# A message's three terms in two words per element: one graph layer on one core of Trainium2

## The chip, the cores and the metric

The kernel runs on one core of a Trainium2 chip. The core has a matrix engine (TensorE, PE in the rows; its weight loads are PEld), a vector engine (VectorE, DVE), a scalar engine (ScalarE, ACT), GpSimd (POOL) and a queue engine that issues DMAs (SyncE, SP). They run side by side and wait for each other through semaphores. The metric is the device time of one execution in microseconds (us), the median of several runs. One further execution was taken with the hardware profiler; all rows below are from it.

## The reference

One layer of a graph network over 2500 nodes and 82500 edges, 256 features, all in float32:

```python
h = jnp.maximum(_layernorm(x, axis=-1), 0.0)
e = relu(edge_attr @ We1 + be1) @ We2 + be2          # 82500 x 256 -> 512 -> 256
msg = relu(h[src] + e)                               # one message per edge
out_h = segment_sum(msg, dst, num_segments=2500)     # edges come sorted by dst
out = x + relu(((1 + eps) * h + out_h) @ Wn1 + bn1) @ Wn2 + bn2
```

Nearly all of the work is the edge network and the sum of its messages by node.

## The kernel before, in words

**Blocks.** The edges are cut into 162 blocks of 512 (`EB`), the last one of 132 that is handled as two sets of 128. A block goes through these steps, each engine running its own program:

- The block's features are loaded (SP), transposed by VectorE (`TR`, L699) into `eT`, and split into a rounded part `eT_hi` (ScalarE, L558) and the rest `eT_lo` (VectorE, `E_LO`, L707).
- `M1` (L430 to L432): 24 matmuls of 512 columns give the hidden layer in PSUM, three products (hi*hi, lo*hi, hi*lo) for each of 4 x 2 tiles.
- `HIDDEN` (ScalarE, L567 and L571) applies bias and relu, `HID_LO` (VectorE, L724) forms the rest `hid_lo`.
- `M2` (L445 to L447): 48 matmuls of 256 columns give the edge term in the PSUM banks `psM`.
- `MSG` (VectorE, L732) adds the gathered rows `hg` of `h` (GpSimd's indirect DMAs, L368) to `psM` and writes `pre`, in two halves q = 0 and 1.
- `MSG_HI` (ScalarE, L578) writes relu of `pre` into `msg`, again in two halves.
- `MSG_REST` (VectorE, L743) splits the message into three terms that sum to it exactly enough in bf16: the first term is the top 16 bits of the float32 message, the second the top 16 bits of what is left, the third the top 16 bits of what is left then. The top 16 bits of a float32 word are read as a bf16 through a view of the same memory, so the first subtraction reads the message and its own top half, and the second reads the result and its top half. The second waits for the first through `mmid_done`.
- `SEL` (VectorE, L774) makes a 0/1 matrix `sel` of 512 edges by 32 nodes.
- `AGG` (L458): 16 matmuls in bf16 sum the messages by node: for each of the 4 sets of 128 edges, four matmuls with 32 weight columns each, one on each quarter of the array (`tile_position`), stream a quarter of the features, 64 features x 3 terms = 192 columns, into one bank `psA`.
- `ADD` (VectorE, L778 and L787) adds the three terms up (`sum_pieces`) and adds the sums to the node table `acc`.

**Order.** PE's loop is M1(b), AGG(b-2), M2(b-1). VectorE's is TR(b+1), HID_LO(b), ADD(b-2), E_LO(b+1), SEL(b-1), MSG(b-1) with MSG_REST(b-1) at its end, and ScalarE's is HIDDEN(b), E_HI(b+1), MSG_HI(b-1). All tiles that pass from one engine to another are doubled by the block's parity (`par`). After the blocks, the node network runs over 20 tiles of nodes with the same M1 and M2.

**What the change touches.** The tile `msg` is four sets x three words x 256 features of float32 for each partition; word plane c holds term c's float32 value, and `msg_top` is the view of its upper halves, so that the matmul's moving operand reads every second bf16 (a step of 4 bytes), 64 of them from each of three planes. `MSG_HI` writes plane 0 without gaps, `MSG_REST` reads plane c and writes plane c + 1 without gaps, and `psA` has the term as its outer and the feature as its inner dimension, which `sum_pieces` reads across.

Of the kernel before, what the change touches and what calls it, by code (L numbers as in the profile page):

```python
# [38 lines left out]
ALU = mybir.AluOpType  # L39
ACT = mybir.ActivationFunctionType  # L40
AX = mybir.AxisListType
# [3 lines left out]
BF16 = mybir.dt.bfloat16  # L45

P = 128
NODES = 2500
EDGES = 82500
F = 256  # L50
HID = 512
EB = 512
J = EB // P
# [6 lines left out]
JL = -(-LEFT // P)  # L60
# [4 lines left out]
FQ = F // (P // Q)  # L65
PIECES = 3
# [9 lines left out]
def gnn_program(nc, x, src, dst, edge, We1, be1, We2, be2, Wn1, bn1, Wn2, bn2, eps, out):  # L76
    assert SKIP * SL == JL * P - LEFT and WIN % J == 0 and BLOCKS % 2 == 0 and JL <= 2 and BLOCKS > P and EB == 4 * P
    ctx = ExitStack()
    with ctx:
        def sb(name, shape, dt=F32):  # L80
            return ctx.enter_context(nc.sbuf_tensor(name, shape, dt))

        def bank(name, shape):
            return ctx.enter_context(nc.psum_tensor(name, shape, F32))

        def sem(name):
            return ctx.enter_context(nc.semaphore(name))
# [28 lines left out]
        hg = [sb(f"hg{i}", [P, J, F]) for i in range(2)]  # L116
        pre = [sb(f"pre{q}", [P, 2, F]) for q in range(2)]

        msg = [sb(f"msg{i}", [P, J, PIECES, F]) for i in range(2)]
        msg_top = [m[:, :, :, :].bitcast(BF16)[:, :, :, 1::2] for m in msg]  # L120
        sel = [sb(f"sel{i}", [P, J, Q], BF16) for i in range(2)]
        sel_x = sb("sel_x", [P, J, Q], BF16)
        node_id = sb("node_id", [P, P])
# [4 lines left out]
        summed = sb("summed", [P, FQ])  # L128
# [33 lines left out]
        psT = [bank(f"psT{k}", [P, EB]) for k in range(KF)]  # L162
        psH = [bank(f"psH{i}", [P, EB]) for i in range(3)]
        psM = [bank(f"psM{q}", [P, 2, F]) for q in range(2)]
        psA = bank("psA", [P, PIECES, FQ])
        H_BANK = [0, 1, 2, 0]
        src_banks = [psM[q][:, :, :].rearrange("p a b -> p (a b)") for q in range(2)]
        dst_banks = [psT[k][:, :] for k in range(KF)]
# [46 lines left out]
        mhi_done = sem("mhi_done")  # L215
        mmid_done = sem("mmid_done")
        mlo_done = sem("mlo_done")
# [187 lines left out]
        def _(pe):  # L405
# [48 lines left out]
            def sum_window(par, s, sets):  # L454

                for j in range(sets):
                    for t in range(P // Q):
                        last = nc.tensor.matmul(psA[t * Q:(t + 1) * Q, :, :], s[:, j, :],  # L458
                                                msg_top[par][:, j, :, t * FQ:(t + 1) * FQ],
                                                start=(j == 0), stop=(j == sets - 1), tile_position=(0, t * Q))  # L460
                return last

            def AGG(b, par, first=False, sets=J):
                more = pe.value_load(win_row[0:1, bass.ds(4 * b + 1, 1)], min_val=0, max_val=NW - 1)
                before = pe.snap(extra, min_val=0, max_val=BLOCKS * NW)
                pe.wait_ge(mlo_done, 2 * b + 2)
                pe.wait_ge(sel_done, b + 1)

                if not first:
                    pe.wait_ge(added, b)  # L470
                    pe.wait_ge(addedx, before + 1)
                sum_window(par, sel[par], sets).then_inc(agg_done, 1)
                return before, more

            def AGGX(b, par, state, sets=J):

                before, more = state
                with pe.If(more > 0):
                    with pe.Fori(1, more + 1) as w:
                        pe.wait_ge(added, b + 1)  # L480
                        pe.wait_ge(selx_done, before + w)
                        pe.wait_ge(addedx, before + w)
                        sum_window(par, sel_x, sets).then_inc(aggx_done, 1)
                pe.reg_add(extra, extra, more)
# [16 lines left out]
            with pe.Fori(0, LOOP) as i:  # L501
                for u in range(2):
                    b = 2 * i + 3 + u
# [4 lines left out]
            b = BLOCKS - 1  # L508
# [10 lines left out]
            for g in range(GROUPS + 1):  # L519
                b = BLOCKS + g  # L520
# [9 lines left out]
        def _(act):  # L530
# [23 lines left out]
            def E_HI(b, par, first=False):  # L554
                act.wait_ge(tr_done, b + 1)
                if not first:
                    act.wait_ge(m1_done, 4 * b - 4)
                nc.scalar.copy(eT_hi[par][:, :, :], eT[:, :, :]).then_inc(ehi_done, 1)  # L558
# [15 lines left out]
            def MSG_HI(b, par):  # L574

                for q in range(2):
                    act.wait_ge(pre_done, 2 * b + q + 1)
                    nc.scalar.activation(msg[par][:, 2 * q:2 * q + 2, 0, :], pre[q][:, :, :], ACT.Relu  # L578
                                         ).then_inc(mhi_done, 1)

            def RELU(g):
# [48 lines left out]
            for g in range(3):  # L630
                ACC_INIT(g)
            HIDDEN(2, 0, "e")
            MSG_HI(0, 0)
            E_HI(3, 1)
            for g in range(3, GROUPS):
                ACC_INIT(g)
            MSG_HI(1, 1)

            with act.Fori(0, LOOP) as i:
                for u in range(2):  # L640
                    b = 2 * i + 3 + u
                    HIDDEN(b, 1 - u, "e")
                    E_HI(b + 1, u)
                    MSG_HI(b - 1, u)
            b = BLOCKS - 2
# [8 lines left out]
            MSG_HI(b, 0)  # L654

            act.wait_ge(pre_done, 2 * BLOCKS)
            nc.scalar.activation(msg[1][:, 0:JL, 0, :], pre[0][:, 0:JL, :], ACT.Relu).then_inc(mhi_done, 2)
            E_HI(BLOCKS, 0)
            for g in range(GROUPS):
                if g + 1 < GROUPS:  # L660
# [5 lines left out]
        def _(dve):  # L666
# [60 lines left out]
            def MSG(b, half, par):  # L727
                for q in range(2):
                    dve.wait_ge(m2_done, 4 * b + 2 * q + 2)
                    if q == 0:  # L730
                        dve.wait_ge(gathered[par], 16 * J * half + 16 * J)
                    nc.vector.tensor_tensor(pre[q][:, :, :], psM[q][:, :, :], hg[par][:, 2 * q:2 * q + 2, :],  # L732
                                            ALU.add).then_inc(pre_done, 1)
                dve.wait_ge(mhi_done, 2 * b + 2)
                MSG_REST(b, par, J)

            def MSG_REST(b, par, sets):

                m, top = msg[par], msg_top[par]
                for c, done in ((0, mmid_done), (1, mlo_done)):  # L740
                    if c == 1:
                        dve.wait_ge(mmid_done, 2 * b + 2)
                    nc.vector.tensor_tensor(m[:, 0:sets, c + 1, :], m[:, 0:sets, c, :], top[:, 0:sets, c, :],  # L743
                                            ALU.subtract).then_inc(done, 2)

            extra = dve.alloc_register("dve_further_windows")
            dve.reg_mov(extra, 0)
# [27 lines left out]

            def sum_pieces():

                return nc.vector.tensor_reduce(summed[:, :], psA[:, :, :].rearrange("p c f -> p f c"), AX.X, ALU.add)  # L778

            def ADD(b, w):  # L780
                w_first, _ = w
                w_next = window_at(w_first, 1, NW)
                dve.wait_ge(agg_done, b + 1)
                sum_pieces().then_inc(sum_done, 1)
                dve.wait_ge(sum_done, b + 1)
                for w, mask in ((w_first, in_first), (w_next, in_next)):
                    last = nc.vector.scalar_tensor_tensor(window(w), summed[:, :], mask[:, bass.ds(b, 1)], window(w),  # L787
                                                          ALU.mult, ALU.add)
                last.then_inc(added, 1)

            def ADDX(b, w):

                w_first, more = w
                with dve.If(more > 0):
                    before = dve.snap(extra, min_val=0, max_val=BLOCKS * NW)

                    def select(k):

                        nc.vector.scalar_tensor_tensor(sel_x[:, :, :], ids, first_id[:, bass.ds(k, 1)], wanted(b),
                                                       ALU.add, ALU.is_equal).then_inc(selx_done, 1)  # L800

                    select(1)
                    with dve.Fori(1, more + 1) as k:
                        dve.wait_ge(aggx_done, before + k)
                        sum_pieces().then_inc(sumx_done, 1)
                        dve.wait_ge(sumx_done, before + k)
                        w = window_at(w_first, k)
                        nc.vector.tensor_tensor(window(w), summed[:, :], window(w), ALU.add).then_inc(addedx, 1)
                        with dve.If(more > k):

                            select(k + 1)
                dve.reg_add(extra, extra, more)
# [54 lines left out]
            for g in range(DVE_GROUPS):  # L867

                dve.wait_ge(z_done, GROUPS - DVE_GROUPS + g + 1)
                c = slice(g * J, (g + 1) * J)  # L870
# [59 lines left out]
            b = BLOCKS - 1  # L930
# [10 lines left out]
            for g in range(GROUPS):  # L941
                c = slice(g * S, (g + 1) * S)
# [9 lines left out]
                                    ).then_inc(pre_done, 2)  # L952
            dve.wait_ge(mhi_done, 2 * b + 2)
            MSG_REST(b, 1, JL)
            ADD(b - 1, next_w)
            ADDX(b - 1, next_w)
# [10 lines left out]
            for g in range(GROUPS + 1):  # L967
                b = BLOCKS + g
# [43 lines left out]
```

## Time and profile before

| what | value |
|---|---|
| median of 3 runs | 2052.66 us (2051.59 to 2053.08) |
| the profiled execution's own time | 2054.36 us |
| its span, first to last instruction | 2052.5 us |
| granted TensorE clock, mean | 0.991 |
| PE busy | 2001.4 us |
| DVE busy | 1636.1 us |
| ACT busy | 1220.3 us |
| POOL busy | 849.3 us |

Busy time is that of an engine's instructions laid over each other. The profiled execution's time is 1.86 us longer than its span. Times in the rows that follow are from the span's start.

### The profile page before, as it was taken

What the parts mean: (1) busy time and instruction counts of PE and PEld (TensorE: products, weight loads), DVE (VectorE), ACT (ScalarE), POOL (GpSimd) and SP (SyncE); (2) the same over time, 40 slices, a digit from 0 to 9 for tenths busy, and PEclk for the clock granted to TensorE, in tenths of its full rate; (3) what the DMA queues carried; (4) which work ended last, traced back from release to release, by engine and by line L of the source; (5) the groups of instructions that cost most, each with busy time, mean ns of one, the idle gap of its engine ahead of it and who ended that gap; (6) DMA issues with size and microseconds to landing.
All of it is one profiled execution on the core that took longest, in us unless ns stands there. A gap on an engine that the chain in (4) does not pass through costs nothing.

```text
span 2052.5 us, 45934 instructions
## 1 busy us (share of the span) xinstructions
PE 2001.4 (98%) x14584; PEld 1742.2 (85%) x14585; DVE 1636.1 (80%) x2412; ACT 1220.3 (59%) x1847; POOL 849.3 (41%) x828
## 2 busy tenths in 40 slices
PE   4899999999999999999999999999999999999969
PEld 4788888888888888888888888888888888888858
DVE  8887888888788788878878878888887887888775
ACT  4665665665666566566566656656656665665643
POOL 4544443444444444344344444434444444443410
PEclk9999999999999999999999999999999999999989
DMA  7455554444444444434444444444444444444222
GB/s 172 114 107 100 97 103 88 82 91 93 82 87 94 85 84 92 89 82 88 96 82 87 94 85 84 91 90 82 88 96 82 86 93 87 84 91 91 64 62 80
DMA packets 396737, 186.03 MB, mean 91 GB/s; under 512 B 363684, under 2 KB 375024, under 8 KB 396722
## 3 DMA queue, kind: packets, MB, share of 16 engines
q1 hardware_dynamic: 362962, 99.03, 26.6%
q0 software_dynamic: 31104, 84.98, 17.3%
q10 hardware_dynamic: 2656, 1.84, 0.4%
q8 instruction: 8, 0.13, 0.0%
q14 instruction: 7, 0.06, 0.0%
HBM read 177.95 MB, written 5.19 MB: 89 GB/s over the span
## 4 chain that ended last, share of the span: by engine, by line
PE 95%; DVE 2%; DMA 1%; SPq 1%; issue 1%; ACT 0%; POOL 0%; ACTq 0%; DVEq 0%; POOLq 0%
PE psM L445 17%; PE psM L446 15%; PE psM L447 15%; PE psH L430 15%; PE psH L432 15%; PE psH L431 15%; PE psA L458 4%; DVE xh L862 1%; DMA xh<-in_x_dram 0%; SPq L275 0%; DMA h_rows<-h_sb 0%; DVE acc L943 0%; DMA hg<-h_rows,idx_now 0%; SPq L268 0%; POOL hg L368 0%
## 5 line engine op out<-in xcount | busy, mean ns | idle before, releaser
L368 POOL DMA_INDIRECT hg<-h_rows,idx_now x648 | 796.9, 1230 | 281.5 <-issue 153.9
L445 PE MATMUL psM<-w2e_hi,hid_hi 128*128 128x256 f32 x2580 | 741.3, 287 | 2.6 <-DVE pre L732 2.6
L447 PE MATMUL psM<-w2e_hi,hid_lo 128*128 128x256 f32 x2580 | 724.5, 281 | 0.0
L446 PE MATMUL psM<-w2e_lo,hid_hi 128*128 128x256 f32 x2580 | 724.4, 281 | 0.0
L430 PE MATMUL psH<-eT_hi,w1e_hi 128*128 128x512 f32 x1296 | 516.2, 398 | 17.0 <-DVE eT_lo L707 13.9
L571 ACT ACTIVATE hid<-psH,b1e 128x512 f32<-128x512 f32 x648 | 442.7, 683 | 149.2 <-DVE hid_lo L724 149.2
L578 ACT ACTIVATE msg<-pre 128x512 f32<-128x512 f32 x322 | 203.4, 632 | 548.9 <-DVE pre L732 548.9
L724 DVE TENSOR_TENSOR hid_lo<-hid,hid_hi 128x512 fp32r<-128x512 f32 x664 | 439.5, 682 | 106.5 <-ACT hid L571 105.9
L431 PE MATMUL psH<-eT_lo,w1e_hi 128*128 128x512 f32 x1296 | 514.3, 397 | 0.0
L432 PE MATMUL psH<-eT_hi,w1e_lo 128*128 128x512 f32 x1296 | 513.8, 396 | 0.0
L445 PEld LDWEIGHTS psM<-w2e_hi,hid_hi 128*128 128x128 f32 x2580 | 487.0, 189 | 29.6 <-issue 29.5
L743 DVE TENSOR_TENSOR msg<-msg 128x1024 f32<-128x1024 f32 x324 | 395.4, 1220 | 141.1 <-ACT msg L578 123.6
L446 PEld LDWEIGHTS psM<-w2e_lo,hid_hi 128*128 128x128 f32 x2580 | 487.4, 189 | 0.0
L447 PEld LDWEIGHTS psM<-w2e_hi,hid_lo 128*128 128x128 f32 x2580 | 486.5, 189 | 0.0
L567 ACT ACTIVATE hid_hi<-psH,b1e 128x512 fp32r<-128x512 f32 x648 | 444.2, 685 | 58.1 <-PE psH L432 5.6
L362 POOL COPY idx_now<-src_col 128x4 int32 (+1 forms) x162 | 30.1, 186 | 812.5 <-DVE pre L732 802.7
L732 DVE TENSOR_TENSOR pre<-psM,hg 128x512 f32<-128x512 f32 x322 | 220.7, 686 | 108.5 <-PE psM L447 106.7
L430 PEld LDWEIGHTS psH<-eT_hi,w1e_hi 128*128 128x128 f32 x1296 | 245.3, 189 | 70.9 <-DVE eT_lo L707 13.8
L432 PEld LDWEIGHTS psH<-eT_hi,w1e_lo 128*128 128x128 f32 x1296 | 245.4, 189 | 60.1
L431 PEld LDWEIGHTS psH<-eT_lo,w1e_hi 128*128 128x128 f32 x1296 | 245.7, 190 | 52.0
L707 DVE TENSOR_TENSOR eT_lo<-eT,eT_hi 128x1024 fp32r<-128x1024 f32 x167 | 203.3, 1217 | 5.8 <-ACT eT_hi L558 5.8
L699 DVE STREAM_TRANSPOSE eT<-e_in 128x1024 f32<-128x1024 f32 x162 | 200.5, 1238 | 0.8 <-DMA e_in<-in_edge_attr_dram 0.8
(97 smaller groups left out, 838.2 us busy)
## 6 DMA issues: line engine op xcount, KB each, us to landing
e_in<-in_edge_attr_dram SPq DMA_DIRECT2D x644, 128.0 KB, 4.1
hg<-h_rows,idx_now POOLq DMA_INDIRECT x648
h_rows<-h_sb SPq DMA_DIRECT2D x5, 512.0 KB, 2.9
h_sb<-xh SPq DMA_DIRECT2D x16, 160.0 KB, 4.8
out_dram<-pre SPq DMA_DIRECT2D x9, 256.0 KB, 2.1
xh<-in_x_dram SPq DMA_DIRECT2D x4, 512.0 KB, 7.4
hg<-in_x_dram SPq DMA_DIRECT2D x4, 512.0 KB, 4.2
hg<-in_L_gnn_We_dram ACTq DMA_DIRECT2D x4, 128.0 KB, 2.7
```

The costliest lines, as they stand in the source:

```text
L368: pool.indirect_dma_start(out=hg[par][:, j, :], out_offset=None, in_=htab, in_offset=bass.IndirectOffsetOnAxis(ap=idx_now[par][:, j:j + 1] ...
L430: nc.tensor.matmul(ps, hi[:, k, c], eT_hi[par][:, k, 0:n], start=(k == 0), stop=False)
L431: nc.tensor.matmul(ps, hi[:, k, c], eT_lo[par][:, k, 0:n], start=False, stop=False)
L432: last = nc.tensor.matmul(ps, lo[:, k, c], eT_hi[par][:, k, 0:n], start=False, stop=(k == KF - 1))
L445: nc.tensor.matmul(ps, hid_hi[par][:, k, c], hi[:, k, :], start=(k == 0), stop=False)
L446: nc.tensor.matmul(ps, hid_hi[par][:, k, c], lo[:, k, :], start=False, stop=False)
L447: last = nc.tensor.matmul(ps, hid_lo[par][:, k, c], hi[:, k, :], start=False, stop=(k == KH - 1))
L567: nc.scalar.activation(hid_hi[par][:, m, 0:n], psH[H_BANK[m]][:, 0:n], ACT.Relu, bias=b1[kind][:, m:m + 1])
L571: nc.scalar.activation(hid[:, m % 2, 0:n], psH[H_BANK[m]][:, 0:n], ACT.Relu, bias=b1[kind][:, m:m + 1]).then_inc(hfull_done, 1)
L724: nc.vector.tensor_tensor(hid_lo[par][:, m, 0:n], hid[:, m % 2, 0:n], hid_hi[par][:, m, 0:n].bitcast(F32), ALU.subtract).then_inc(hlo_done, 1)
L732: nc.vector.tensor_tensor(pre[q][:, :, :], psM[q][:, :, :], hg[par][:, 2 * q:2 * q + 2, :], ALU.add).then_inc(pre_done, 1)
L743: nc.vector.tensor_tensor(m[:, 0:sets, c + 1, :], m[:, 0:sets, c, :], top[:, 0:sets, c, :], ALU.subtract).then_inc(done, 2)
```

## The change

Each element of a message now owns two neighbouring float32 words, that is four bf16 halves, 0 to 3, where half 1 is the upper half of word 0 and half 3 that of word 1. ScalarE writes the message into word 0 of each element (a step of two words). The first subtraction takes half 1 from word 0 and writes word 1. The second takes half 3 from word 1 and writes its result as a bf16 into half 2, the lower half of word 1, over bits that are not needed again. So halves 1, 2 and 3 are the first, the third and the second term, side by side. The matmul of `AGG` reads for each of 64 features the halves 1 to 3, and `psA` has the term as its inner dimension, which `sum_pieces` reads without a step. The two tiles `msg` shrink from 12 KiB to 8 KiB per partition each. No instruction is added, removed or moved on any engine, and no wait changes.

```diff
--- before.py
+++ after.py
@@ -116,8 +116,9 @@
         hg = [sb(f"hg{i}", [P, J, F]) for i in range(2)]
         pre = [sb(f"pre{q}", [P, 2, F]) for q in range(2)]
 
-        msg = [sb(f"msg{i}", [P, J, PIECES, F]) for i in range(2)]
-        msg_top = [m[:, :, :, :].bitcast(BF16)[:, :, :, 1::2] for m in msg]
+
+        msg = [sb(f"msg{i}", [P, J, F, 2]) for i in range(2)]
+        half = [m[:, :, :, :].bitcast(BF16) for m in msg]
         sel = [sb(f"sel{i}", [P, J, Q], BF16) for i in range(2)]
         sel_x = sb("sel_x", [P, J, Q], BF16)
         node_id = sb("node_id", [P, P])
@@ -162,7 +163,7 @@
         psT = [bank(f"psT{k}", [P, EB]) for k in range(KF)]
         psH = [bank(f"psH{i}", [P, EB]) for i in range(3)]
         psM = [bank(f"psM{q}", [P, 2, F]) for q in range(2)]
-        psA = bank("psA", [P, PIECES, FQ])
+        psA = bank("psA", [P, FQ, PIECES])
         H_BANK = [0, 1, 2, 0]
         src_banks = [psM[q][:, :, :].rearrange("p a b -> p (a b)") for q in range(2)]
         dst_banks = [psT[k][:, :] for k in range(KF)]
@@ -456,7 +457,7 @@
                 for j in range(sets):
                     for t in range(P // Q):
                         last = nc.tensor.matmul(psA[t * Q:(t + 1) * Q, :, :], s[:, j, :],
-                                                msg_top[par][:, j, :, t * FQ:(t + 1) * FQ],
+                                                half[par][:, j, t * FQ:(t + 1) * FQ, 1:4],
                                                 start=(j == 0), stop=(j == sets - 1), tile_position=(0, t * Q))
                 return last
 
@@ -575,7 +576,7 @@
 
                 for q in range(2):
                     act.wait_ge(pre_done, 2 * b + q + 1)
-                    nc.scalar.activation(msg[par][:, 2 * q:2 * q + 2, 0, :], pre[q][:, :, :], ACT.Relu
+                    nc.scalar.activation(msg[par][:, 2 * q:2 * q + 2, :, 0], pre[q][:, :, :], ACT.Relu
                                          ).then_inc(mhi_done, 1)
 
             def RELU(g):
@@ -654,7 +655,7 @@
             MSG_HI(b, 0)
 
             act.wait_ge(pre_done, 2 * BLOCKS)
-            nc.scalar.activation(msg[1][:, 0:JL, 0, :], pre[0][:, 0:JL, :], ACT.Relu).then_inc(mhi_done, 2)
+            nc.scalar.activation(msg[1][:, 0:JL, :, 0], pre[0][:, 0:JL, :], ACT.Relu).then_inc(mhi_done, 2)
             E_HI(BLOCKS, 0)
             for g in range(GROUPS):
                 if g + 1 < GROUPS:
@@ -736,12 +737,12 @@
 
             def MSG_REST(b, par, sets):
 
-                m, top = msg[par], msg_top[par]
-                for c, done in ((0, mmid_done), (1, mlo_done)):
-                    if c == 1:
-                        dve.wait_ge(mmid_done, 2 * b + 2)
-                    nc.vector.tensor_tensor(m[:, 0:sets, c + 1, :], m[:, 0:sets, c, :], top[:, 0:sets, c, :],
-                                            ALU.subtract).then_inc(done, 2)
+                m, h = msg[par][:, 0:sets, :, :], half[par][:, 0:sets, :, :]
+                nc.vector.tensor_tensor(m[:, :, :, 1], m[:, :, :, 0], h[:, :, :, 1], ALU.subtract
+                                        ).then_inc(mmid_done, 2)
+                dve.wait_ge(mmid_done, 2 * b + 2)
+                nc.vector.tensor_tensor(h[:, :, :, 2], m[:, :, :, 1], h[:, :, :, 3], ALU.subtract
+                                        ).then_inc(mlo_done, 2)
 
             extra = dve.alloc_register("dve_further_windows")
             dve.reg_mov(extra, 0)
@@ -775,7 +776,7 @@
 
             def sum_pieces():
 
-                return nc.vector.tensor_reduce(summed[:, :], psA[:, :, :].rearrange("p c f -> p f c"), AX.X, ALU.add)
+                return nc.vector.tensor_reduce(summed[:, :], psA[:, :, :], AX.X, ALU.add)
 
             def ADD(b, w):
                 w_first, _ = w
```

## Rows read from the trace of the kernel before

**Rows 1.** The page: engines' busy time, and the chain that ended last by engine.
```profile
PE 2001.4 (98%) x14584; PEld 1742.2 (85%) x14585; DVE 1636.1 (80%) x2412; ACT 1220.3 (59%) x1847; POOL 849.3 (41%) x828
...
PE 95%; DVE 2%; DMA 1%; SPq 1%; issue 1%; ACT 0%; POOL 0%; ACTq 0%; DVEq 0%; POOLq 0%
```

**Rows 2.** Windows of line L458 alone: stretch, length, PE, PEld, granted clock, DMA, GB/s.
```profile
1000.00:1117.00 117.00, 5.28 (x160) 2.93 (x160) 1.00 0.42 86
```

**Rows 3.** Timeline of PE about one AGG: start, duration (us), line, tiles, form, count.
```profile
1008.50 0.39 PE L432 MATMUL psH<-eT_hi,w1e_lo 128*128 128x512 f32 x1
1008.81 0.53 PE L458 MATMUL psA<-msg,sel 128*32 128x192 bf16 x16
1009.27 0.38 PE L445 MATMUL psM<-w2e_hi,hid_hi 128*128 128x256 f32 x1
1009.50 0.28 PE L446 MATMUL psM<-w2e_lo,hid_hi 128*128 128x256 f32 x1
```

**Rows 4.** The same AGG in windows that start later: its last 12, 8, 4 matmuls.
```profile
1008.91 0.43 PE L458 MATMUL psA<-msg,sel 128*32 128x192 bf16 x12
...
1009.00 0.34 PE L458 MATMUL psA<-msg,sel 128*32 128x192 bf16 x8
...
1009.09 0.26 PE L458 MATMUL psA<-msg,sel 128*32 128x192 bf16 x4
```

**Rows 5.** Timeline of PE, from the end of M2 into the next M1.
```profile
1014.25 0.28 PE L447 MATMUL psM<-w2e_hi,hid_lo 128*128 128x256 f32 x1
...
1014.96 0.28 PE L447 MATMUL psM<-w2e_hi,hid_lo 128*128 128x256 f32 x1
1015.08 0.40 PE L430 MATMUL psH<-eT_hi,w1e_hi 128*128 128x512 f32 x1
...
1015.55 0.40 PE L432 MATMUL psH<-eT_hi,w1e_lo 128*128 128x512 f32 x1
```

**Rows 6.** Timeline of DVE, 1003 to 1016 us; in brackets the idle time before.
```profile
1003.32 0.69 DVE L732 TENSOR_TENSOR pre<-psM,hg 128x512 f32<-128x512 f32 x1 [0.56 <-PE psM L447]
1004.77 2.56 DVE L743 TENSOR_TENSOR msg<-msg 128x1024 f32<-128x1024 f32 x2 [0.77 <-ACT msg L578]
...
1011.58 0.35 DVE L778 TENSOR_REDUCE summed<-psA 128x64 f32<-128x192 f32 x1
...
1012.50 1.22 DVE L707 TENSOR_TENSOR eT_lo<-eT,eT_hi 128x1024 fp32r<-128x1024 f32 x1
...
1015.28 0.69 DVE L732 TENSOR_TENSOR pre<-psM,hg 128x512 f32<-128x512 f32 x1 [0.76 <-PE psM L447]
```

**Rows 7.** Timeline of ACT, same stretch: the message's second half.
```profile
1004.04 0.63 ACT L578 ACTIVATE msg<-pre 128x512 f32<-128x512 f32 x1 [0.62 <-DVE pre L732]
```

**Rows 8.** Waits, whole span: who for whom, us in total, times, longest.
```profile
DVE msg L743 <- ACT msg L578: 123.6, 161, 0.8
DVE pre L732 <- PE psM L447: 106.7, 157, 0.8
```

**Rows 9.** Groups by line and shape: count, busy us, mean ns, idle before.
```profile
L743 DVE TENSOR_TENSOR msg<-msg 128x1024 f32<-128x1024 f32 x322 | 394.6, 1225 | 140.3 <-ACT msg L578 123.6
...
L787 DVE SCALAR_TENSOR_TENSOR acc<-summed,in_first,acc 128x64 f32 x162 | 46.2, 285 | 26.8 <-DVE summed L778 26.2
...
L743 DVE TENSOR_TENSOR msg<-msg 128x256 f32<-128x256 f32 x2 | 0.9, 426 | 0.7 <-ACT msg L657 0.6
...
L886 DVE SCALAR_TENSOR_TENSOR in_next<-win_row,part_q,narrow 128x162 f32<-128x162 int32 x1 | 0.5, 525 | 0.0
...
L885 DVE TENSOR_SCALAR narrow<-win_row 128x162 f32<-128x162 int32 x1 | 0.3, 298 | 0.0
...
L888 DVE TENSOR_SCALAR in_first<-in_next 128x162 f32<-128x162 f32 x1 | 0.2, 246 | 0.0
...
L847 DVE TENSOR_SCALAR var_e<-mv 128x20 f32<-128x20 f32 x1 | 0.2, 176 | 0.0
L853 DVE TENSOR_SCALAR std<-std 128x20 f32<-128x20 f32 x1 | 0.2, 176 | 0.0
```

## The prediction

> **What bounds the kernel now.** Read the page first: PE is busy 98% of the span and takes 95% of the chain that ended last [rows 1], so only what happens on PE, or what newly makes PE wait, moves the end. Then the timeline of PE about one AGG. Steady matmuls set a rate: six starts of 256 columns lie between 1014.25 and 1014.96 us, 0.118 us each, and two of 512 between 1015.08 and 1015.55, 0.235 us each [rows 5]; that is 2.18 columns per ns for both. The granted clock there is 1.00, the 2.4 GHz level [rows 2]. The 16 matmuls of AGG run as four groups of four that lie over each other: the groups start at 1008.81, 1008.91, 1009.00 and 1009.09 [rows 3, 4], 0.10, 0.09 and 0.09 us apart. 192 columns at 2.18 per ns are 0.088 us. So four bf16 streams with a step of 4 bytes already go at the rate of one float32 stream without gaps.
>
> What AGG costs in a block: from the last M1 matmul to the first of M2 pass 1009.27 - 1008.50 = 0.77 us where 0.235 would do, and the next start is 0.23 us on where 0.118 would do [rows 3, 5]. Together 0.65 us, times 162 blocks 105 us. Only the four groups' streaming, about 4 x 0.09 us, can depend on how the terms lie; the rest stands at the change between the two kinds of matmul.
>
> Last, VectorE, the next busiest at 80% [rows 1]. In each block it stands still 0.68 us (106.7 / 157) before `pre` until M2's second half is done [rows 8], 0.56 and 0.76 us in two neighbouring blocks [rows 6]. That is all its slack: its own circle, from one `pre` at 1003.32 to the next at 1015.28, takes 11.96 us, and what is added inside it beyond 0.68 us makes it the bound. The consumers have more: the terms are ready at 1007.33 and AGG starts at 1008.81, 1.48 us later [rows 3, 6]; `eT_lo` is ready at 1013.72 and M1 starts at 1015.08, 1.36 us later [rows 5, 6].
>
> **The change part by part.** No instruction is added, removed or moved, on any engine or queue, and no wait is added; four kinds of instruction get other patterns.
>
> *AGG, 2580 matmuls.* Still 192 columns, but in 64 runs of three neighbouring halves that begin on an odd half. Upside: if packed bf16 streams went at the full 2.4 columns per ns, a group would take 0.080 us; the four groups take 0.37 us (0.10 + 3 x 0.09), so 0.05 us a block and 162 x 0.05 = 8.1 us in all. Downside: if each run cost one column time more, 64 / 2.18 = 29 ns a group, 4 x 29 x 162 = 19 us. No row shows a short run in a matmul, so both ends stay. I take 0, since two layouts, float32 without gaps and bf16 with a step, have the same rate: what limits the stream is not how the bytes lie.
>
> *MSG_REST, 322 large subtractions, 1225 ns each [rows 9].* All operands now step two words, or four halves; element count and kind of operation stay. The slope is (1225 - 426) / 768 = 1.04 ns per element [rows 9]. Three rows tell of steps. L886 reads one source with a step of four words: 525 ns for 162 elements; from L787, the same operation on 64 elements without a step, I would expect 285 + 98 x 1.04 = 387, so the step costs 138 / 162 = 0.85 ns per element. L885 against L888, same count, one source: 298 against 246 ns, again a price for a step of four words. L847 reads its source with a step of two words, from an odd word: 176 ns, and L853, 20 elements without a step, takes 176 as well [rows 9]; at 0.85 ns the difference would be 17 ns. So a step of two words reads for nothing, and I take 0; a gain is not to be had at an unchanged count, and would only lengthen VectorE's wait. The other end, with writes in mind for which no row has a step: 0.85 ns on 1024 elements, 0.87 us per subtraction.
>
> Two pages of the Trainium skill differ on this. "SBUF — State Buffer" (Door 1, the note on cachelines) has lines of 16 bytes and the full rate where two accesses in a row fall in each line: by it two words' step is free and four words' is not, and rows L847 and L886 agree. "Vector Engine (DVE) Microarchitecture Reference" (5.2, Measured stream behaviour on trn2) says that a port keeps its rate only in "runs of ≥ 2 address-adjacent 4-byte words", which speaks against this change: its table goes from 1.054 to 1.73 and up to 2.51 ns per column, an estimate of 0.69 to 1.49 us per subtraction and, beyond the slack, of 113 to 371 us in all. L847 with 20 elements is against it, but too short, and a read alone, to settle it.
>
> *MSG_HI.* 0.63 us for half a block [rows 7]; its second half lies in the chain, as VectorE waits 0.77 us for it [rows 6, 8]. With a step of two words I take 0; the other end is 0.85 x 512 = 0.44 us on that chain, which alone stays under the 0.68 us of slack: no price.
>
> *sum_pieces.* 0.35 us [rows 6], read with a step before, without one now. If it gets shorter, VectorE's wait takes it; if it got as much dearer as L886, 0.85 x 192 = 0.16 us, the slack covers it.
>
> *The sum.* 0 on PE, 0 beyond the slack on VectorE and ScalarE. The profiled execution's own time, 2054.36 us (span 2052.5 and 1.86 around), stays; it was 1.70 us over the median of the runs, so the runs should stay at 2052.7 us.
>
> **The rivals.**
> - *VectorE becomes the bound (slower).* The steps cost in both subtractions what L886 shows: 2 x 0.87 = 1.74 us a block. Beyond 0.68 us of slack that leaves 1.06 us, times 161 full blocks 171 us: 2224 us, and 2294 if ScalarE's 0.44 us comes with it. It decides from 0.33 ns per element on (0.68 us over 2048 elements), that is from a subtraction of about 1.57 us on. For it: no row has a stepped write, nor bf16 written with a step. Against it: L847.
> - *AGG streams faster.* The 0.05 us a block from above: 2052.7 - 8.1 = 2044.6 us. For it: the groups stand at 2.18 columns per ns under a clock of 2.4 GHz. Against it: so do the float32 matmuls, which changed nothing in their layout to be there.
> - *AGG streams slower.* A column time per run of three: 2052.7 + 19 = 2072 us. For it: 64 runs in place of three, each from an odd half. Against it: the streams of before begin on odd halves too.
>
> That the change doesn't do what it says can't be here: counts, tiles and order of the instructions follow from the text, and only durations are open.
>
> **How the numbers follow.** Forecast, no change that can be told: 0.55. VectorE the bound: 0.14. AGG slower: 0.08. AGG faster: 0.20, which counts as faster wherever it saves over 4.1 us, half of its bound. Something else slower: 0.03. Runs of this kernel agree so well that about 0.2%, 4.1 us, is the least that can be told. So faster 0.20, same 0.55, slower 0.25. The range goes from just under AGG faster to just over AGG slower, 2043 to 2075 us, and leaves out VectorE as the bound and little else, some 0.17. The forecast's own range is 2048 to 2057 us.
>
> **What would show it.** L743 stays at 1225 ns, in two lines now, and L578 at 0.63 us; VectorE's wait for PE before `pre` stays near 0.68 us a block; AGG's groups stay 0.09 us apart, and PE's 95% of the chain stays. If L743 passes 1.57 us, that wait vanishes and M1 or M2 begins to wait for VectorE. If the groups of AGG draw together or apart with all else in place, one of the two other rivals holds. The prediction is wrong if the time leaves 2048 to 2057 us.

## The result: 67 us slower, and VectorE is the bound

The changed kernel takes 2119.15 us (median of 4 runs, 2118.28 to 2120.89) against 2052.12 us for the kernel before (4 runs): a ratio of 1.0327, 95% interval 1.0309 to 1.0345. The forecast was no change, at 2052.7 us, and the range ended at 2075 us.

The page of the changed kernel, engines' busy time and the chain that ended last by engine and by line; it answers to [rows 1]:

```profile
PE 2032.0 (96%) x14584; PEld 1751.7 (83%) x14585; DVE 1802.0 (85%) x2412; ACT 1201.6 (57%) x1847; POOL 965.7 (46%) x828
...
DVE 37%; issue 33%; DVEq 13%; ACT 11%; PE 3%; DMA 1%; ACTq 1%; SPq 1%; POOL 0%; POOLq 0%
DVE msg L741 9%; DVE pre L733 7%; DVE hid_lo L725 6%; ACT hid L572 6%; ACT msg L579 5%; DVE eT L700 5%; DVEq L761 4%; DVEq L762 4%; DVE summed L779 3%; DVE sel L775 2%; DVE acc L788 2%; DVEq L721 1%; DVE eT_lo L708 1%; DVE msg L744 1%; DVE xh L863 1%
```

In the chain, "issue" is time in which an engine waited for nothing that the profile shows, and DVEq is VectorE's sequencer, which hands it its instructions. Instruction counts are the same, and PE has gone from 95% of the chain to 3%. PE is still busy 96% of a span that is longer, which shows how little a busy share says about who waits for whom. VectorE's busy time grew by 166 us. GpSimd's grew as well, by 116 us: a gather (L368, now L369) took 1409 ns in the mean where it took 1230. That is not what made the kernel slower, since `pre` waited only 2.9 us for gathers, as the next lines show.

Groups by line and shape of the changed kernel (count, busy us, mean ns, idle before it); they answer to [rows 9] and [rows 7]. Each subtraction has a line of its own now, L741 the first and L744 the second:

```profile
L744 DVE TENSOR_TENSOR msg<-msg 128x1024 bf16<-128x1024 f32 x161 | 400.1, 2485 | 16.8
L733 DVE TENSOR_TENSOR pre<-psM,hg 128x512 f32<-128x512 f32 x322 | 206.2, 681 | 2.9 <-DMA hg<-h_rows,idx_now 2.9
...
L579 ACT ACTIVATE msg<-pre 128x512 f32<-128x512 f32 x322 | 203.5, 668 | 436.3 <-DVE pre L733 436.3
L741 DVE TENSOR_TENSOR msg<-msg 128x1024 f32<-128x1024 f32 x161 | 197.5, 1227 | 129.2 <-ACT msg L579 129.2
```

The first subtraction takes 1227 ns, as before; the second takes 2485 ns instead of 1225. And the line of `pre` has lost its wait for PE: of 106.7 us [rows 8] nothing is left, only 2.9 us for a gather.

Waits, who for whom, us in total, times, longest. One of the kernel before:

```profile
ACT hid L571 <- DVE hid_lo L724: 153.5, 161, 2.0
```

And of the changed kernel:

```profile
ACT hid L572 <- DVE hid_lo L725: 373.0, 162, 2.7
...
PE psA L459 <- DVE msg L744: 34.0, 81, 3.5
```

The wait has changed sides: in 81 blocks PE stands before AGG until L744 is done, and ScalarE's wait for VectorE has more than doubled.

Timeline of VectorE in the changed kernel, one circle (all that VectorE does for a block) from the first subtraction to the next (start, duration in us, line; idle time before it in brackets), beside [rows 6]:

```profile
1000.55 1.23 DVE L741 TENSOR_TENSOR msg<-msg 128x1024 f32<-128x1024 f32 x1 [0.81 <-ACT msg L579]
1001.88 2.48 DVE L744 TENSOR_TENSOR msg<-msg 128x1024 bf16<-128x1024 f32 x1
1004.17 1.25 DVE L700 STREAM_TRANSPOSE eT<-e_in 128x1024 f32<-128x1024 f32 x1
...
1010.81 1.28 DVE L733 TENSOR_TENSOR pre<-psM,hg 128x512 f32<-128x512 f32 x2
1012.90 1.23 DVE L741 TENSOR_TENSOR msg<-msg 128x1024 f32<-128x1024 f32 x1 [0.81 <-ACT msg L579]
```

The transpose that follows the two subtractions in the kernel before, from its timeline:

```profile
1007.25 1.24 DVE L699 STREAM_TRANSPOSE eT<-e_in 128x1024 f32<-128x1024 f32 x1
```

Before, 1007.25 - 1004.77 = 2.48 us pass from the first subtraction's start to the transpose's [rows 6]; now 1004.17 - 1000.55 = 3.62 us. That is 1.14 us more, a little less than the 1.26 us of the durations, since the longer instruction overlaps more with the next. ScalarE's link adds 0.04 us (a wait of 0.81 in place of 0.77). Against it stands the slack: the second `pre` waited 0.68 us for PE, and when it follows the first directly the two overlap by a further 0.08 us (two of 0.68 us in 1.28), 0.76 us together. 1.18 - 0.76 = 0.42 us in 161 full blocks are 68 us; 67 were measured. (The last block is no full one: it holds 68 edges in one set of 128, not 132 in two, as AGG's 2580 = 161 x 16 + 4 matmuls show.) The circle itself says nearly the same: 12.35 us from L741 to L741 where 11.96 passed before, 0.39 us a block or 63 us.

Timeline of PE about one AGG of the changed kernel, beside [rows 3]:

```profile
1016.29 0.39 PE L433 MATMUL psH<-eT_hi,w1e_lo 128*128 128x512 f32 x1
1017.09 0.62 PE L459 MATMUL psA<-msg,sel 128*32 128x192 bf16 x16 [0.41 <-DVE msg L744]
1017.64 0.38 PE L446 MATMUL psM<-w2e_hi,hid_hi 128*128 128x256 f32 x1
```

Here PE stands still for 0.41 us before AGG. From AGG's first matmul to M2's pass 0.55 us, where 0.46 passed before (1009.27 - 1008.81). AGG is dearer too, by 0.09 us a block, but PE has time to spare now.

### The profile page after: what moved, and what is told of

Same layout as the page of the kernel before. It is cut to its first block, busy times and chain, and to the rows that moved or that the text cites. A ratio compares the mean times of both kernels' runs of the same rounds, so it can differ in the third digit from the quotient of the medians.

```text
span 2117.3 us, 45934 instructions
## 1 busy us (share of the span) xinstructions
PE 2032.0 (96%) x14584; PEld 1751.7 (83%) x14585; DVE 1802.0 (85%) x2412; ACT 1201.6 (57%) x1847; POOL 965.7 (46%) x828
## 4 chain that ended last, share of the span: by engine, by line
DVE 37%; issue 33%; DVEq 13%; ACT 11%; PE 3%; DMA 1%; ACTq 1%; SPq 1%; POOL 0%; POOLq 0%
DVE msg L741 9%; DVE pre L733 7%; DVE hid_lo L725 6%; ACT hid L572 6%; ACT msg L579 5%; DVE eT L700 5%; DVEq L761 4%; DVEq L762 4%; DVE summed L779 3%; DVE sel L775 2%; DVE acc L788 2%; DVEq L721 1%; DVE eT_lo L708 1%; DVE msg L744 1%; DVE xh L863 1%
## 5 line engine op out<-in xcount | busy, mean ns | idle before, releaser
L369 POOL DMA_INDIRECT hg<-h_rows,idx_now x648 | 912.8, 1409 | 281.3 <-issue 153.8
L431 PE MATMUL psH<-eT_hi,w1e_hi 128*128 128x512 f32 x1296 | 522.3, 403 | 14.2 <-DVE eT_lo L708 11.5
L744 DVE TENSOR_TENSOR msg<-msg 128x1024 bf16<-128x1024 f32 x162 | 400.9, 2475 | 16.9
L741 DVE TENSOR_TENSOR msg<-msg 128x1024 f32<-128x1024 f32 x162 | 197.9, 1222 | 129.8 <-ACT msg L579 129.2
L733 DVE TENSOR_TENSOR pre<-psM,hg 128x512 f32<-128x512 f32 x322 | 206.2, 681 | 2.9 <-DMA hg<-h_rows,idx_now 2.9
```

The costliest lines, as they stand in the source:

```text
L369: pool.indirect_dma_start(out=hg[par][:, j, :], out_offset=None, in_=htab, in_offset=bass.IndirectOffsetOnAxis(ap=idx_now[par][:, j:j + 1] ...
L431: nc.tensor.matmul(ps, hi[:, k, c], eT_hi[par][:, k, 0:n], start=(k == 0), stop=False)
L741: nc.vector.tensor_tensor(m[:, :, :, 1], m[:, :, :, 0], h[:, :, :, 1], ALU.subtract).then_inc(mmid_done, 2)
L744: nc.vector.tensor_tensor(h[:, :, :, 2], m[:, :, :, 1], h[:, :, :, 3], ALU.subtract).then_inc(mlo_done, 2)
```

## The experiments

Two theories after the result. First: the second subtraction's write made VectorE the bound, and AGG's runs cost 15 us that are hidden behind it. Its rival: VectorE's stepped reads, AGG inside VectorE's circle, or ScalarE carry part of the 67 us. Open besides: what about the write costs, the half word, the step, or that it goes into the word that is being read. The changed kernel and three edits of it form a square of two costs (neither, AGG's runs alone, the write alone, both), and two kernels measure instruction forms one by one. The edits are shown shortened: engine names and semaphores are left out, and so are the same edit for the last block and the one that fits `sum_pieces` to the order of `psA`.

### The write taken away: e1_third_word

```diff
+        third = [sb(f"third{i}", [P, J, F]) for i in range(2)]
-  activation(msg[par][:, 2 * q:2 * q + 2, :, 0], pre[q][:, :, :], ACT.Relu)
+  activation(msg[par][:, 2 * q:2 * q + 2, :, 0].bitcast(F32R), pre[q][:, :, :], ACT.Relu)
-  tensor_tensor(h[:, :, :, 2], m[:, :, :, 1], h[:, :, :, 3], ALU.subtract)
+  tensor_tensor(third[par][:, 0:sets, :], m[:, :, :, 1], h[:, :, :, 3], ALU.subtract)
```

> The changed kernel, but the second subtraction writes float32 words without a step into a tile of its own, and the message is rounded when ScalarE writes it, so that its third term is zero: the third term is left out of the sums. AGG still reads its runs of three halves, the first subtraction and ScalarE still step two words. If the second subtraction's write is what makes VectorE the bound: it takes 1.22 us, VectorE waits for PE again, and the time is that of before and AGG's dearer streaming, (348 - 282) + (202 - 177) = 92 ns in 162 blocks, 15 us: about 2067 us. Rival, the price lies in its stepped reads: 2.48 us and 2119 us as with the change.

Measured: 2062.62 us against 2052.57 us on the same chip, ratio 1.0050 (1.0033 to 1.0066). Its group of the second subtraction, and its wait before `pre`:

```profile
L745 DVE TENSOR_TENSOR third<-msg 128x1024 f32<-128x1024 f32 x161 | 197.2, 1225 | 16.8
```

```profile
DVE pre L734 <- PE psM L449: 107.3, 157, 0.7
```

With stepped reads kept and only the write changed, the subtraction is back at 1225 ns and VectorE's slack is back at 107.3 us. So the reads are free and the write is the cost; the rival falls. PE makes up 95% of the chain again. What is left, 10 us (7 to 14 by the interval), is put down to AGG's runs, and e5_both_mended below, which has neither, bears that out. 15 us were expected. From AGG to M2 still pass 0.55 us in this run (1001.12 - 1000.57), so AGG's 0.09 us a block is there in full; where PE gains back a part of it isn't shown.

### AGG read in other orders: e2_terms_in_rows and e3_both

```diff
-        psA = bank("psA", [P, FQ, PIECES])
+        psA = bank("psA", [P, PIECES, FQ])
-  half[par][:, j, t * FQ:(t + 1) * FQ, 1:4],
+  half[par][:, j, t * FQ:(t + 1) * FQ, 1:4].rearrange("p f c -> p c f"),
```

> The changed kernel with AGG's matmuls reading the same halves in the order of before: three runs of 64, now with a step of four halves, and the node sums laid as before. If runs of three are what made AGG's groups 0.116 us apart, they are 0.09 us again; if it is the step or the place of the halves, 0.116 us. The time: where VectorE alone is the bound, 2119 us as with the change, since AGG only waits longer; if AGG's price stands in VectorE's circle as well, 15 us less, 2104 us.

> Both edits in one: the second subtraction to a tile of its own in float32 words without a step, with the message rounded and its third term left out, and AGG's halves in three runs of 64. If these two are all that costs, PE is the bound as before: 2052 us. If ScalarE's dearer write (668 against 632 ns) or the smaller tiles' other places cost too, more than 2056 us.

Measured: 2124.88 us, ratio 1.035 (1.0333 to 1.0367), for the order alone; 2107.03 us, ratio 1.0255 (1.023 to 1.0281), for the order and the write of e1_third_word together. Both expectations missed. PE about one AGG in e3_both:

```profile
1010.41 0.40 PE L434 MATMUL psH<-eT_hi,w1e_lo 128*128 128x512 f32 x1
1010.73 0.88 PE L460 MATMUL psA<-msg,sel 128*32 128x192 bf16 x16
1011.55 0.39 PE L447 MATMUL psM<-w2e_hi,hid_hi 128*128 128x256 f32 x1
```

From AGG to M2 pass 0.82 us where 0.46 passed before: 0.36 us in 162 blocks, 58 us, close to the 54 us of the result, with PE as the bound (95% of its chain). Three runs of 64 with a step of four halves stream at about half the rate. So it is not the run of three alone that costs; the place of the halves costs by itself, and more than the run of three, which the change had already chosen as the better order. In e2_terms_in_rows this dearer AGG uses up PE's spare time: PE is back at 89% of its chain, and its wait for L744 falls from 34.0 to 5.1 us. With PE alone at 2107 and VectorE alone at 2119 us the two loops lie close together; how 2125 us come of that was not taken apart.

### The write alone, and neither: e4_agg_as_before and e5_both_mended

```diff
+        line = [h.rearrange("p j f c -> p j (f c)") for h in half]
-  half[par][:, j, t * FQ:(t + 1) * FQ, 1:4],
+  line[par][:, j, 2 * FQ * t + 1:2 * FQ * t + 6 * FQ + 1:2],
 # e5_both_mended also:
+        third = [sb(f"third{i}", [P, J, F])[:, :, :].bitcast(BF16)[:, :, 0::2] for i in range(2)]
-  tensor_tensor(h[:, :, :, 2], m[:, :, :, 1], h[:, :, :, 3], ALU.subtract)
+  tensor_tensor(third[par][:, 0:sets, :], m[:, :, :, 1], h[:, :, :, 3], ALU.subtract)
```

> The changed kernel with its second subtraction as it is, but AGG's 192 columns are every second half, without runs, as before the change; so it sums other halves than the three terms. If VectorE's circle alone sets the time of the changed kernel, AGG's faster streaming only makes PE wait longer: 2119 us, and L744 at 2.48 us. If AGG's price stands in that circle too (VectorE waits for it before it adds up), up to 92 ns in 162 blocks less, 2104 us. AGG's groups: 0.085 us apart.

> Both costs taken away, with the two words per element kept for the first subtraction and for ScalarE: the second subtraction writes bf16 into every second half of a tile of its own (the third term is left out of the sums), and AGG reads every second half of the message's tile, so sums other halves than the terms. If the write of single halves at a step of four and AGG's runs are all that costs, the second subtraction takes 1.31 us as behind the output, VectorE waits for PE again, and the time is that of before: 2052 us within 4. If ScalarE's dearer write or the tiles' other places cost by themselves, over 2057 us.

Measured: e4_agg_as_before 2118.70 us, ratio 1.0323 (1.0306 to 1.0340), the same as the changed kernel; e5_both_mended 2051.70 us, ratio 1.0001 (0.9991 to 1.0010), the same as before. The second subtraction in e4_agg_as_before:

```profile
L745 DVE TENSOR_TENSOR msg<-msg 128x1024 bf16<-128x1024 f32 x161 | 400.1, 2485 | 16.8
```

And in e5_both_mended, with its wait before `pre`:

```profile
L746 DVE TENSOR_TENSOR third<-msg 128x1024 bf16<-128x1024 f32 x161 | 217.6, 1352 | 16.8
```

```profile
DVE pre L735 <- PE psM L450: 90.3, 157, 0.6
```

The square is closed: neither cost 2052 us, AGG's runs alone 2063, the write alone 2119, both 2119. So AGG's price is wholly hidden in the changed kernel, and ScalarE's 36 ns and the moved tiles cost nothing while VectorE has slack to take them. e5_both_mended also shows the slack at work: its subtraction is 127 ns dearer than before, the wait gives up 16 us of 107, and the time does not move.

### What about the write costs: p1_forms

Each instruction stands on a line of its own behind the last output; `two` and `far` are tiles of two words per element, `flat` one of one word, with `_h` their halves.

```diff
+ L1059  two[:, :, 1]      <- two[:, :, 0], two_h[:, :, 1]      # first subtraction
+ L1060  two_h[:, :, 2]    <- two[:, :, 1], two_h[:, :, 3]      # second, as changed
+ L1061  two_h[:, :, 0]    <- the same sources
+ L1062  far_h[:, :, 2]    <- the same sources
+ L1063  far_h[:, :, 3]    <- the same sources
+ L1064  every second half of far <- the same sources
+ L1065  halves of far without a step <- the same sources
+ L1066  far[:, :, 1] (float32 words) <- the same sources
+ L1068  far_h[:, :, 2]    <- flat, flat
+ matmuls, 16 a line: L546 runs of three from half 1; L551 the same halves as three runs of 64;
+   L556 runs of three from half 0; L561 no step; L566 every second half;
+   128 columns: L571 runs of two from half 2; L576 runs of two from half 1; L581 no step
```

> The changed kernel, nothing taken out, with instructions added behind its last output, so that each shows its own duration. VectorE, subtractions of 1024 elements: first and second as the change has them (1.22 and 2.48 us in its loop), then the second with its bf16 result written elsewhere: into the other word's half, into halves of another tile at the same step, into upper halves, into every second half, into halves without a step, and as float32 words with and without a step. Theory A (half a word written alone costs a second pass): 2.4 us wherever single halves are written, also to another tile or from sources without a step; 1.2 us for float32 words and for halves without a step. Theory B (writing into the word that is read): 2.4 us only there, 1.2 us in another tile. Theory C (a bf16 result as such): 2.4 us also for halves without a step. TensorE, 16 matmuls in groups of four for each of eight moving patterns: if the odd run of three halves costs, 0.116 us a group also from half 0, and 0.088 us for 192 columns without runs at any step; if the odd start costs, 0.088 us from half 0, and of the two patterns of 128 columns in runs of two the one from half 1 above 0.059 us, the one from half 2 at it. ScalarE, 512 elements: words at a step of two some 10 ns above those without; single halves, by theory A, some 0.4 us above.

Its timeline of VectorE:

```profile
2119.54 1.23 DVE L1059 TENSOR_TENSOR acc<-acc 128x1024 f32<-128x1024 f32 x1
2120.80 2.42 DVE L1060 TENSOR_TENSOR acc<-acc 128x1024 bf16<-128x1024 f32 x1
2123.26 2.42 DVE L1061 TENSOR_TENSOR acc<-acc 128x1024 bf16<-128x1024 f32 x1
2125.72 2.42 DVE L1062 TENSOR_TENSOR acc<-acc 128x1024 bf16<-128x1024 f32 x1
2128.17 2.43 DVE L1063 TENSOR_TENSOR acc<-acc 128x1024 bf16<-128x1024 f32 x1
2130.63 1.31 DVE L1064 TENSOR_TENSOR acc<-acc 128x1024 bf16<-128x1024 f32 x1
2131.98 1.22 DVE L1065 TENSOR_TENSOR acc<-acc 128x1024 bf16<-128x1024 f32 x1
2133.23 1.23 DVE L1066 TENSOR_TENSOR acc<-acc 128x1024 f32<-128x1024 f32 x1
...
2135.75 2.43 DVE L1068 TENSOR_TENSOR acc<-acc 128x1024 bf16<-128x1024 f32 x1
```

2.42 us wherever bf16 halves are written four apart: into the word that is read (L1060), beside it (L1061), into another tile (L1062), upper halves (L1063), from sources without a step (L1068). So theory B, that writing into the word being read costs, falls, and theory C falls with L1065. Theory A fits all these but not L1064: every second half is also one half per word, and takes 1.31 us. Not the half word as such costs, but the half word at a wider step; float32 words at the same step of 8 bytes cost nothing (L1066). Reading halves four apart cost VectorE nothing either: L1059, L1065 and L1066 do so. ScalarE behaved alike: 0.66 us for words at a step of two, 1.34 us for single halves at a step of four.

Its timeline of PE, 16 matmuls a row, so that a quarter of the distance of two starts is one group of four:

```profile
2113.12 0.62 PE L546 MATMUL psA<-h_sb,sel 128*32 128x192 bf16 x16
2113.57 0.86 PE L551 MATMUL psA<-h_sb,sel 128*32 128x192 bf16 x16
2114.24 0.63 PE L556 MATMUL psA<-h_sb,sel 128*32 128x192 bf16 x16
2114.69 0.50 PE L561 MATMUL psA<-h_sb,sel 128*32 128x192 bf16 x16
2115.02 0.52 PE L566 MATMUL psA<-h_sb,sel 128*32 128x192 bf16 x16
2115.37 0.40 PE L571 MATMUL psA<-h_sb,sel 128*32 128x128 bf16 x16
2115.61 0.41 PE L576 MATMUL psA<-h_sb,sel 128*32 128x128 bf16 x16
2115.84 0.40 PE L581 MATMUL psA<-h_sb,sel 128*32 128x128 bf16 x16
```

Per group: 0.112 us for runs of three from half 1, 0.168 for the three long runs with a step of four halves, 0.112 for runs of three from half 0, 0.082 without a step, 0.088 for every second half. Runs of two take 0.060 and 0.058 us from half 2 and half 1. So the odd start is innocent, a run of three costs as much as four columns (0.112 against 0.082), and a run of two costs next to nothing (the 16 matmuls last 0.40 and 0.41 us, and 0.40 without a step). Columns without runs were expected at 0.088 us at any step; at a step of two halves that is what they take, but at a step of four nearly twice as much.

### How the price grows with the step: p2_steps

512 elements, or 16 matmuls a line:

```diff
+ bf16 written, sources of two words' step: L1069 every second half; L1070 every third; L1071 every fourth;
+   L1072 every eighth; L1073 runs of two halves in each 8 bytes, from half 2 (sources without a step or in pairs)
+ L1076, L1078  float32 words written at steps of 2 and 4
+ L1079  float32 words read at a step of 4 by both sources, written without a step
+ matmuls: L551 runs of three from half 1; L556 63 runs of two from half 3, into the next 8 bytes;
+   L561 every third half; L566 every eighth, 128 columns; L571 runs of four in 16 bytes;
+   L576 38 runs of five in 16 bytes; L581 no step
```

> Instructions behind the last output of the changed kernel again. VectorE, 512 elements: bf16 written at steps of 1, 2, 3, 4 and 8 halves, and in runs of two halves in every 8 bytes, from half 2 and from half 1; float32 words at steps of 1, 2, 3 and 4; reads of words at steps of four (both sources, one), two and one. Theory D (an 8-byte unit that gets a single half costs a second pass): 0.69 us at steps of 1 and 2, between at 3, 1.2 us at 4 and 8, 0.69 us for runs of two, from half 1 dearer. Theory E (any step of 8 bytes): as at 4 halves for words at a step of two, too, which the first run speaks against. Words at a step of four read: 0.85 ns per element dearer, from the row of before. TensorE: theory P (two neighbouring columns come at once only out of one aligned 8-byte unit): runs of two from half 3, which straddle, 0.110 us for 126 columns; step 8 halves 0.115 us for 128; runs of four in 16 bytes 0.083 us; runs of five 1.4 times the 0.082 us of 190 columns without runs, 0.114 us. Theory Q (each odd run is filled up by one column): runs of five 0.098 us, runs of two from half 3 0.055 us.

VectorE:

```profile
2119.10 0.73 DVE L1069 TENSOR_TENSOR acc<-acc 128x512 bf16<-128x512 f32 x1
2119.87 1.01 DVE L1070 TENSOR_TENSOR acc<-acc 128x512 bf16<-128x512 f32 x1
2120.92 1.29 DVE L1071 TENSOR_TENSOR acc<-acc 128x512 bf16<-128x512 f32 x1
2122.24 2.42 DVE L1072 TENSOR_TENSOR acc<-acc 128x512 bf16<-128x512 f32 x1
2124.70 0.69 DVE L1073 TENSOR_TENSOR acc<-acc 128x512 bf16<-128x512 f32 x1
...
2126.92 0.69 DVE L1076 TENSOR_TENSOR acc<-acc 128x512 f32<-128x512 f32 x1
...
2128.52 1.07 DVE L1078 TENSOR_TENSOR acc<-acc 128x512 f32<-128x512 f32 x1
2129.63 1.06 DVE L1079 TENSOR_TENSOR acc<-acc 128x512 f32<-128x512 f32 x1
```

Theory D holds at 2, 3 and 4 halves and for the runs of two, and falls at 8: 2.42 us, nearly twice the 1.29 us at 4, where a second pass would have stayed at 1.2. Theory E falls with L1076. The price of a single half keeps growing with the step, and evenly: 0.73, 1.01, 1.29, 2.42 us at 2, 3, 4, 8 are 0.28 us for each further half. What in the memory makes it so was not settled. Words at a step of four, read or written, cost 0.37 us on 512 elements, 0.72 ns each; the prediction had 0.85 from L886.

PE:

```profile
2112.29 0.61 PE L551 MATMUL psA<-h_sb,sel 128*32 128x192 bf16 x16
2112.73 0.50 PE L556 MATMUL psA<-h_sb,sel 128*32 128x126 bf16 x16
2113.05 0.69 PE L561 MATMUL psA<-h_sb,sel 128*32 128x192 bf16 x16
2113.57 1.09 PE L566 MATMUL psA<-h_sb,sel 128*32 128x128 bf16 x16
2114.47 0.54 PE L571 MATMUL psA<-h_sb,sel 128*32 128x192 bf16 x16
2114.83 0.56 PE L576 MATMUL psA<-h_sb,sel 128*32 128x190 bf16 x16
2115.22 0.50 PE L581 MATMUL psA<-h_sb,sel 128*32 128x192 bf16 x16
```

Per group: runs of five 0.098 us, which is theory Q's number and not P's 0.114; runs of four 0.090, near the 0.082 without runs. But runs of two that reach into the next 8 bytes take 0.080 us for 126 columns, between Q's 0.055 and P's 0.110, and Q has no answer to the steps (0.130 us every third half, 0.225 for 128 columns every eighth). So an odd run being filled up by one column fits all the runs that were tried but the runs of two that lie across two units of 8 bytes. The steps, taken by themselves, again lie on a line: every second, third, fourth and eighth half take 0.088, 0.130, 0.168 and (for 128 columns, scaled to 192) about 0.34 us, 0.042 to 0.044 us for each half of step. Why the time follows the step in this way, and why a run across two units costs, is measured but not explained.

## Why the prediction was wrong, point by point

- **What bounds the kernel, and the slack: right in kind.** PE bound before, and what VectorE gets beyond its slack becomes the time. e5_both_mended stayed inside it and cost nothing; the change went beyond it. The 0.68 us was a little low: by durations alone 1.26 + 0.04 - 0.68 us would have cost 100 us, and 67 were measured, as instructions that follow each other directly overlap more.
- **First subtraction: right.** A step of two words, read and now also written, is free: 1227 ns (L741).
- **Second subtraction: the step that failed.** The prediction put both subtractions under one answer, "a step of two words reads for nothing, and I take 0". Its evidence was a read of float32 words (L847). The second subtraction writes bf16 halves, for which no row had a step, and it cost 1.26 us, as p1_forms shows because bf16 halves are written four apart; the other end named, 0.87 us, was too low as well, since it was taken from a four-word read. What the sentence "no row has a stepped write, nor bf16 written with a step" called unknown deserved far more than the 0.14 given to it, and an estimate of its own, separate from the first subtraction's.
- **AGG: taken as 0, and that failed too; the downside was the true one.** The forecast of one column time per run, 29 ns a group, came out as 0.112 against 0.088 us, 24 ns. The reason given for 0, that what limits the stream is not how the bytes lie, was wrong: the two layouts of before were both ones that cost next to nothing, and a step of four halves halves the rate. In the changed kernel it stayed without effect on the time, as VectorE was the later one (e4_agg_as_before).
- **MSG_HI and sum_pieces: near enough.** 668 against 632 ns, not 0 but inside the slack (e5_both_mended); the reduction takes 350 ns as before.
- **The rival.** "VectorE becomes the bound" is what happened, through one subtraction and not two: its 1.74 us and 2224 us were a sum of 0 and 1.26, of which 0.42 us a block came through. Its threshold held, as the two subtractions average 1.86 us where it named 1.57. Its sign held in part: VectorE's wait vanished, but PE's wait came before AGG, not before M1 or M2.
- **The two pages of the Trainium skill.** "Vector Engine (DVE) Microarchitecture Reference" (5.2) asks for runs of two adjacent words; here words at a step of two ran at the full rate, read and written (L1059, L1066), so the measurement decides against that wording. "SBUF — State Buffer" (Door 1, the note on cachelines) asks for two accesses in each 16-byte line and draws from it that one can step 4 fp32 or 8 bf16 for free. Its count of accesses agrees with the words (a step of two free, of four 0.72 ns an element dearer), but the 4 fp32 that it draws from it do not; the prediction went by the count alone. For halves both fail: at a step of four they fall twice in each such line and took twice the time, written by VectorE or ScalarE or read by PE, and at a step of eight VectorE's write took 2.42 us for 512 where 0.73 us is the time at a step of two.

## What to carry to other kernels

Ask of every operand apart: is it read or written, of what width, at what step in bytes. A row that clears one of these clears none of the others, and an edit whose two instructions differ in one of them needs two terms in the sum. Packing terms of 16 bits side by side saves space, but here it was paid at both ends: at the write, when each half is written by itself at a wide step (1.26 us for 1024 elements), and at the matmul, when the runs are odd (0.112 against 0.088 us a group). Written without a step or in pairs, VectorE paid nothing (0.69 us for 512 elements in pairs), and PE read pairs inside 8 bytes at almost the full rate (0.40 us for 16 matmuls either way).

## What the runs showed of the hardware that was not expected

- VectorE's bf16 result took 1.22 us for 1024 elements without a step, 1.31 us on every second half, 2.42 us on every fourth, wherever it went; on every eighth 512 elements took 2.42 us. From a step of two on each further half added 0.28 us to 512 elements. Read four apart, halves cost VectorE nothing. ScalarE took 0.66 us for 512 bf16 results without a step and 1.34 us on every fourth half.
- A moving operand in bf16 (four matmuls side by side) streamed 192 columns in 0.082 us without a step, 0.088 on every second half, 0.130 on every third, 0.168 on every fourth; runs of three cost four columns and runs of five six, while runs of two and four cost nearly nothing, unless a run of two lies across two units of 8 bytes (0.080 us for 126 columns). All at a granted clock of 1.00, the 2.4 GHz level.
- In the changed kernel PE was busy 96% of the span and made up 3% of the chain that ended last.
